# Two chained transformer layers on one core: input norm and quantisation pieces at other steps, other banks and slots at both ends of the program

## The edit

Input statistics and norm of the next sample stand at steps 24 and 25 instead of 27 and 28, and behind the step's maxima and copies instead of ahead of them; its transposes (`XTURN`) stand at 27 instead of 30. The first two pieces of the quantisation of the second layer's input stand in the window loop (at steps 23 and 24). The first pass takes score steps 0 to 7 of the next pass into slots 41 to 48 (it had steps 0 and 1 in slots 49 and 51; later passes keep these). In the last pass (`alone`) the window scores, their transposes, the values' sums, the Gelu layer's fourth chunk and the gates use the idle banks of the first layer as second buffers, with waits one turn later.

```diff
-NORM, XTURN, WEIGHTS = 27, 30, 28
+NORM, XTURN, WEIGHTS = 24, 27, 28
 EARLY = {FIRST + 16: 0, FIRST + 18: 1}
+BEGIN = {FIRST + 2 * NT + k: k for k in range(GS_)}
...
+        self.alone = self.second and not self.main
+        self.early = {} if not self.ahead else EARLY if self.main else BEGIN
+        self.begun = 0 if not self.main else len(EARLY) if index > 1 else len(BEGIN)
...
+    def score_banks(self, q):
+        return BR[0:2] if self.alone and q % 2 else BL1[0:2]
+    def turn_bank(self, v):
+        return BR[2] if self.alone and v % 2 else BL1[2]
+    def value_bank(self, w):
+        return (BO, BR[3])[w % 2] if self.alone else BL1[w % 2]
+    def hidden_bank(self, c):
+        return BR[0] if self.alone and c == 3 else BL1[c % 3]
+    def gate_banks(self, t):
+        return BR[t % 2 * 2:t % 2 * 2 + 2] if self.alone else BL1[0:2]
...
# quantise: with two parts each part of the first reduction has a piece of its own
-                if c.stop < k:
+                if parts > 1:
                     yield
...
# VectorE, layer0
-                        if plan.ahead and n == NORM:
-                            dv.wait_ge(s.x_loaded, past.x_loaded + 16)
-                            stats(0, X).then_inc(s.ln_var, 1)
-                        if plan.ahead and n == NORM + 1:
-                            dv.wait_ge(s.ln_rstd, past.ln_rstd + 1)
-                            normed(0, X, XN).then_inc(s.ln_done, 1)
-                            if plan.index == 0:
-                                tables()
...
                         yield MID
+                        if plan.ahead and n == NORM:
+                            dv.wait_ge(s.x_loaded, past.x_loaded + 16)
+                            stats(0, X).then_inc(s.ln_var, 1)
+                        if plan.ahead and n == NORM + 1:
+                            dv.wait_ge(s.ln_rstd, past.ln_rstd + 1)
+                            normed(0, X, XN).then_inc(s.ln_done, 1)
+                            if plan.index == 0:
+                                tables()
...
# VectorE, layer1, window loop over q
                         yield
+                        if q == PAIRS:
+                            xq = quantise(dv, ch, XN1[:, :, :], QB, QA, XS)
+                            next(xq)
+                        elif q == PAIRS + 2:
+                            next(xq)
                         yield
...
-                    xq = quantise(dv, ch, XN1[:, :, :], QB, QA, XS)
-                    next(xq)
-                    for _ in range(5):
+                    for _ in range(4):
                         yield
                         if next(xq, OVER) == OVER:
                             dv.sem_inc(s.xq_ready, 1)
+                    yield
...
# TensorE, layer1, window loop over q
-                            else:
+                            elif not plan.alone:
                                 pe.wait_ge(s.s1_sub, past.s1_sub + q)
-                            if q >= 5 and q % 2 == 1:
+                            elif q >= 2:
+                                pe.wait_ge(s.s1_sub, past.s1_sub + q - 1)
+                            if not plan.alone and q >= 5 and q % 2 == 1:
                                 pe.wait_ge(s.ce_ready, past.ce_ready + (q - 3) // 2)
...
-                            if v >= 1:
+                            if v >= 1 and not plan.alone:
                                 pe.wait_ge(s.p1t_ready, past.p1t_ready + v)
+                            elif v >= 2:
+                                pe.wait_ge(s.p1t_ready, past.p1t_ready + v - 1)
...
# TensorE, layer1, gates
-                        else:
+                        elif not plan.alone:
                             pe.wait_ge(s.fh_ready, past.fh_ready + t)
+                        elif t >= 2:
+                            pe.wait_ge(s.fh_ready, past.fh_ready + t - 1)
```

More of the change, by code:

```diff
@@ L166, in plans @@
     for i, plan in enumerate(passes):
-        for n in range(len(EARLY) if plan.main else 0, SLOTS_A):
+        for n in range(plan.begun, SLOTS_A):
             plan.claim(n)
-            if n in EARLY and plan.ahead:
-                passes[i + 1].claim(EARLY[n])
+            if n in plan.early:
+                passes[i + 1].claim(plan.early[n])
     return passes
@@ L320, in q_steps @@
         def q_steps(parts):
-            return 6 * parts - 1
+            return 6 * parts
         def program(layer0, layer1, setup=None):
@@ L344, in program @@
                     tail = setup()
-                n = len(EARLY) if plan.main else 0
+                n = plan.begun
                 while head is not None or tail is not None:
@@ L657, in layer1 @@
                             act.activation(PTS[:, v % 2, :, :, :],
-                                           PS[:, b2_, :].rearrange("p (r j q) -> p r j q", r=2, q=P),
+                                           PS[:, plan.turn_bank(v), :].rearrange("p (r j q) -> p r j q", r=2, q=P),
                                            ACT.Copy).then_inc(s.p1t_ready, 1)
@@ L670, in layer1 @@
                         act.wait_ge(s.ff1_psum, past.ff1_psum + c + 1)
-                        act.activation(GT[:, c, :], PS[:, BL1[c % 3], :], ACT.Gelu, bias=B1[:, c:c + 1])\
+                        act.activation(GT[:, c, :], PS[:, plan.hidden_bank(c), :], ACT.Gelu, bias=B1[:, c:c + 1])\
                             .then_inc(s.gelu_done, 1)
@@ L685, in layer1 @@
                             act.wait_ge(s.fh_ready, past.fh_ready + t - 1)
-                        act.activation(TG1[t % 2][:, 0:IF], PS[:, b0_, 0:IF], ACT.Tanh, scale=0.5)\
+                        act.activation(TG1[t % 2][:, 0:IF], PS[:, plan.gate_banks(t)[0], 0:IF], ACT.Tanh, scale=0.5)\
                             .then_inc(s.ftanh_done, 1)
@@ L923, in layer1 @@
                         if q < PAIRS:
-                            sc = PS[:, b0_:b0_ + 2, 0:QUAD * WIN].rearrange("p r (a k) -> p r a k", k=WIN)
+                            first = plan.score_banks(q)[0]
+                            sc = PS[:, first:first + 2, 0:QUAD * WIN].rearrange("p r (a k) -> p r a k", k=WIN)
                             mx = MX1[:, i, :, :]
@@ L946, in layer1 @@
                             dv.wait_ge(s.o1_psum, past.o1_psum + 2 * v + 2)
-                            o = PS[:, BL1[v % 2], OCOL:OCOL + 8 * 18].rearrange("p (j d) -> p j d", d=9)
+                            o = PS[:, plan.value_bank(v), OCOL:OCOL + 8 * 18].rearrange("p (j d) -> p j d", d=9)
                             ch.link(dv.reciprocal(RC1[:, v % 2, :], o[:, :, HD]))
@@ L980, in layer1 @@
                         dv.wait_ge(s.ftanh_done, past.ftanh_done + t + 1)
-                        ch.link(dv.scalar_tensor_tensor(FH[:, t, :], TG1[i][:, 0:IF], 1.0, PS[:, b0_, 0:IF],
+                        ch.link(dv.scalar_tensor_tensor(FH[:, t, :], TG1[i][:, 0:IF], 1.0,
+                                                        PS[:, plan.gate_banks(t)[0], 0:IF],
                                                         ALU.add, ALU.mult))
                         dv.wait_ge(s.fup_psum, past.fup_psum + t + 1)
-                        dv.scalar_tensor_tensor(FH[:, t, :], FH[:, t, :], 0.5, PS[:, b1b, 0:IF],
+                        dv.scalar_tensor_tensor(FH[:, t, :], FH[:, t, :], 0.5, PS[:, plan.gate_banks(t)[1], 0:IF],
                                                 ALU.mult, ALU.mult).then_inc(s.fh_ready, 1)
@@ L1228, in layer1 @@
                                     rows = slice(32 * (r0 + r), 32 * (r0 + r) + 32)
-                                    last = pe.matmul(PS[WIN * bk:WIN * bk + WIN, BL1[r], 0:QUAD * WIN],
+                                    last = pe.matmul(PS[WIN * bk:WIN * bk + WIN, plan.score_banks(q)[r], 0:QUAD * WIN],
                                                      QP[rows, 0, cols], KP[rows, :, cols], start=True, stop=True)
@@ L1235, in layer1 @@
                             pe.wait_ge(s.p1_exp, past.p1_exp + v + 1)
-                            if v >= 1:
+                            if v >= 1 and not plan.alone:
                                 pe.wait_ge(s.p1t_ready, past.p1t_ready + v)
+                            elif v >= 2:
+                                pe.wait_ge(s.p1t_ready, past.p1t_ready + v - 1)
                             for r in range(2):
                                 for a2 in range(2):
-                                    last = pe.transpose(PS[:, b2_, (2 * r + a2) * P:(2 * r + a2 + 1) * P],
+                                    last = pe.transpose(PS[:, plan.turn_bank(v), (2 * r + a2) * P:(2 * r + a2 + 1) * P],
                                                         PX[:, v % 2, r, 2 * a2:2 * a2 + 2, :]
@@ L1248, in layer1 @@
                             pe.wait_ge(s.p1t_ready, past.p1t_ready + v + 1)
-                            pe.wait_ge(s.s1_sub, past.s1_sub + min(q + 1, PAIRS))
+                            if not plan.alone:
+                                pe.wait_ge(s.s1_sub, past.s1_sub + min(q + 1, PAIRS))
```

(18 more changed lines are left out.)

## The program it belongs to

```python
xn = _layernorm(x)
s = _L0_attn_ref(xn, ...)       # 16 query heads over 4 key/value heads of 64; q and k: rms norm, rope; full softmax
g = _silu(_L0_ffn_ref(xn, ...)) # router: top 2 of 4 groups, top 4 of 16 experts; dense mlp of all experts + shared
x = x + s * g
xn = _layernorm(x)
s = _L1_attn_ref(xn, ...)       # layer norm, 16 heads of 8, windows of 64 at a stride of 32 blended, proj,
                                # residual, layer norm, gelu mlp of 512, residual
g = _silu(_L1_ffn_ref(xn, ...)) # fp4 blockwise quantise x and weights, gate and up to 352, silu, quantise h, down
return x + s * g

def fp4_quant_dequant(x):       # blocks of 16 along the last axis
    scale = jnp.maximum(jnp.max(jnp.abs(xb), -1, keepdims=True) / 6.0, 1e-12)
    idx = jnp.searchsorted(_MID, jnp.abs(xb / scale))
    return _GRID[idx] * jnp.sign(xb / scale) * scale
```

## Baseline

| what | value |
|---|---|
| median of 3 runs | 3738.11 us |
| profiled execution, its time | 3734.76 us |
| profiled execution, its span | 3732.3 us |
| TensorE matmul busy | 3378.3 us, 91% |
| VectorE busy | 2572.1 us, 69% |
| ScalarE busy | 2277.3 us, 61% |
| GpSimd busy | 977.5 us, 26% |
| mean granted TensorE clock | 0.969 |
| share of the ending chain: TensorE, VectorE, issue, ScalarE | 60%, 25%, 7%, 7% |

### Profiler output for the unedited kernel

The page is one execution under the profiler, slowest core; times in us unless marked ns, Lnnn a source line. Parts: engine busy times, 40 slices in busy tenths (PEclk is TensorE's granted clock), DMA queues, the critical chain, the costliest instruction groups (busy, mean ns, idle before and its releaser), DMA issues.

```text
span 3732.3 us, 81365 instructions
## 1 busy us (share of the span) xinstructions
PE 3378.3 (91%) x29449; PEld 2262.8 (61%) x29449; DVE 2572.1 (69%) x5677; ACT 2277.3 (61%) x7121; POOL 977.5 (26%) x1246
## 2 busy tenths in 40 slices
PE   6989899998989989998998999989899898999975
PEld 3556665665656666665665656656565665656644
DVE  6567776767776677676767777677676767767654
ACT  5667575665756656575665756657566565756622
POOL 4140503205050140503305041150502305042010
PEclk8999999999999999999999999999999999999976
DMA  2000000000000000000000000000000000000000
GB/s 69 16 15 2 29 5 24 10 9 25 2 24 10 21 13 2 30 4 24 10 8 26 2 24 10 16 18 2 24 10 24 10 5 29 2 24 7 13 15 4
DMA packets 53336, 57.49 MB, mean 15 GB/s; under 512 B 8848, under 2 KB 35280, under 8 KB 52944
## 3 DMA queue, kind: packets, MB, share of 16 engines
q1 hardware_dynamic: 52944, 52.30, 4.7%
HBM read 47.56 MB, written 4.72 MB: 14 GB/s over the span
## 4 chain that ended last, share of the span: by engine, by line
PE 60%; DVE 25%; issue 7%; ACT 7%; POOL 2%; DMA 0%; SPq 0%; DVEq 0%; ACTq 0%; POOLq 0%
PE PS L1081 12%; PE PS L1088 10%; PE PS L1106 9%; PE PS L1255 4%; PE PS L1229 4%; DVE NMX L824 4%; PE PS L1240 3%; PE PS L1138 2%; DVE ATT L844 2%; ACT SQ L596 2%; PE PS L1175 2%; DVE ATT L846 2%; ACT ATT L561 2%; PE PS L1293 2%; DVE KP L313 2%
## 5 line engine op out<-in xcount | busy, mean ns | idle before, releaser
L561 ACT ACTIVATE ATT<-PS,NMX 128x512 f32<-128x512 f32 x1024 | 694.9, 683 | 523.9 <-DVE NMX L824 522.1
L824 DVE TENSOR_REDUCE NMX<-PS 128x1 f32<-128x512 f32 x1024 | 650.5, 677 | 371.2 <-PE PS L1081 371.1
L1088 PEld LDWEIGHTS PS<-ID,ATT 128*128 128x128 f32 x4096 | 440.6, 141 | 379.6 <-issue 379.6
L1081 PE MATMUL PS<-QKT 64*128 64x512 f32 x2048 | 591.9, 653 | 74.8 <-ACT ATT L561 63.1
L491 POOL COPY GSIL<-REC 128x512 f32<-128x512 f32 x128 | 78.8, 615 | 1848.9 <-DVE REC L821 1848.9
L1088 PE MATMUL PS<-ID,ATT 128*128 128x128 f32 x4096 | 561.0, 280 | 0.0
L1106 PE MATMUL PS<-ATT,VE 128*64 128x128 f32 x8192 | 554.7, 277 | 3.3 <-DVE CXT L816 3.3
L1106 PEld LDWEIGHTS PS<-ATT,VE 128*64 128x64 f32 x8192 | 438.8, 137 | 59.0 <-issue 55.4
L569 ACT ACTIVATE ATT<-PS 128x512 f32<-128x512 f32 x768 | 428.8, 598 | 0.0
L596 ACT ACTIVATE SQ<-PS 128x64 f32<-128x64 f32 x1280 | 268.9, 235 | 147.5 <-PE PS L1138 147.5
L649 ACT ACTIVATE WATT<-WATT 128x512 f32<-128x512 f32 x256 | 161.6, 631 | 245.0 <-DVE WATT L937 153.2
(11 more groups left out here) (189 smaller groups left out, 5718.1 us busy)
## 6 DMA issues: line engine op xcount, KB each, us to landing
X<-in_x SPq DMA_DIRECT2D x32, 256.0 KB, 3.0
X<-weights SPq DMA_DIRECT2D x64, 128.0 KB, 2.9
XN<-weights SPq DMA_DIRECT2D x64, 128.0 KB, 2.9
GSIL<-weights SPq DMA_DIRECT2D x64, 128.0 KB, 2.9
R<-weights SPq DMA_DIRECT2D x64, 128.0 KB, 2.9
out<-X1B SPq DMA_DIRECT2D x16, 256.0 KB, 2.4
WQKV<-in_wqkv SPq DMA_DIRECT2D x1, 768.0 KB, 6.9
WG<-in_wg_t SPq DMA_DIRECT2D x1, 576.0 KB, 4.8
```

What stands on the lines that cost most here:

```text
L561: act.activation(PR[:, u % NP, :], PS[:, plan.bank("scores", u), :], ACT.Exp, bias=NMX[:, u:u + 1], accum_out=SUM[:, u:u + 1]).then_inc(s. ...
L824: dv.tensor_reduce(NMX[:, u:u + 1], PS[:, plan.bank("scores", u), :], AX.X, ALU.max, negate=True).then_inc(s.neg_max, 1)
L1081: pe.matmul(PS[:, banks[half], :], QKT[rows, g, j % 2, t * P:(t + 1) * P], QKT[rows, g, 2, :], start=True, stop=True).then_inc(s.s_psum, 1)
L1088: last = pe.transpose(PS[:, bank, k * P:(k + 1) * P], PR[:, v % NP, k * P:(k + 1) * P], ID[:, :])
```

## Measured

The kernel now needs 0.65% less time.

The kernel after takes 3712.93 us (median of 4 runs, 3708.73 to 3714.88) against 3737.74 us before (median of 4 runs): 24.8 us less, ratio 0.9935 with a 95% interval of 0.9923 to 0.9946. The forecast was 3681 us with a range of 3648 to 3715: the direction and the range hold, but the gain is 44% of the 57 us forecast. The profiled execution has a span of 3706.9 us, TensorE busy for 3353.5 us (90%), a mean granted clock of 0.981 (0.969 before).

The account below looks back on a forecast made before the run. The prediction took TensorE (91% busy) to bound the kernel almost throughout, with gaps at three places. Savings of 26 us (steady passes), 6 us (start) and 25 us (end) sum to 57 us, giving 3681 us, range 3648 to 3715.

Parts of the forecast that it names:

- Steady passes: 15 passes: pieces moved to steps 23 to 27 remove 60% of TensorE's 2.91 us idle, 1.7 us each, 26 us in all.
- Start: First passes: six score steps moved save 21 us plus about 5 us of emptied slots, less 20 us given back; net 6 us.
- the doubled slot: Projection slots taking a moved score step: about 2.45 us should become 5, eight times, giving back 20 us.
- Last pass: Window loop, edge windows and gate loop: second banks save 14 us, more if the clock returns; 25 us counted.
- a returning clock: Window loop: denser work restores 2.4 GHz, period about 2 us, 30 us or more saved; held likelier, 25 us counted for late rise.
- the second case: End of the program: the clock stays low and the second banks alone save 14 us.
- The double buffering: Window loop: two score and turn banks remove gaps, about 0.45 us times 16 from a 3.73 us period.
- The worst case that the forecast named: Whole kernel: doubled slots of 9 us (+26), delayed score steps (+15), low clock (-14): +27 us, 3765 us; slower given 0.03.
- the delay of the score steps: Steady passes, worst case: moved pieces hold up the score steps by 1 us a pass, +15 us.

## Afterwards

### Why the prediction was right in direction and wrong in size

The main cause of the measured time: the change is the sum of large parts of opposite sign. A new wait of TensorE on GpSimd, once in each steady pass, took back most of what the moved work gave. With nothing changed but the order of two GpSimd pieces (the copy of the reciprocal row sums ahead of the norm's reciprocal root) the kernel took 3656.21 instead of 3712.93 us; the stall is worth 56.7 us, more than twice the gain that was measured (24.8 us). With only the norm's statistics put back ahead of the maxima the stall went too, at 3659.99 us.

That the time came out inside the forecast range is luck. A cost of 53 us and a gain of 38 us in the steady passes were both missing from the sum and largely cancelled. Without the extra piece of the quantisation, on which the forecast did not count, the kernel took 3748.18 us, outside the range.

**Steady passes, forecast 26 us saved by filling 60% of TensorE's idle time at steps 27 and 28: 11.1 us came, and the step that failed is the cost of the move, put at nothing.** The forecast took steps 23 to 27 as free because VectorE pauses there, and read VectorE's queue alone. The norm's statistics feed GpSimd, which takes them in program order, ahead of the copy of the reciprocal row sums, and step 24 is one of the steps with such a copy while step 27 is not. With the statistics behind the maxima TensorE waited 2.6 us, and in ten of 14 passes the granted clock then fell to its lower level (0.54 over 3.7 us in the pass read), which cost another 1.6 us: 53.1 us over 14 passes, 3.8 us each. The Trainium skill, page "PSUM — Partial Sum Buffer", section "Engine vs sequencer instructions", says that the queues of ScalarE, VectorE and GpSimd are strictly first in, first out. By that rule a copy whose data are ready cannot pass a root that waits, and the trace agrees: the data were ready at 3261.27 us, the copy began at 3266.20, right behind the root. The norm moved alone made the kernel 25.2 us slower (3762.12 us).

Without the stall the steady passes gain 64.2 us, 4.6 us each where 1.7 were forecast. Where the forecast looked, its term was sound: steps 26 to 30 took 31.8 us before and 29.9 after, 1.8 us less. Its reason was loose, since the row that it called "without a pause worth the name" has VectorE busy 16.03 of 20 us. The norm moved alone already gives 1.7 us of this, so the quantisation pieces moved into the window loop are worth next to nothing there. The transposes of the quantised input, which the change also puts one piece earlier on TensorE, were not tried by themselves.

The rest comes later in the pass, where the forecast had no term. The larger part is the extra piece in the two-part quantisation, which stood in the diff. It let a rope product start behind a reduction alone instead of behind a reduction and three small operations; undoing it alone gave 3748.18 us, 35.3 us more, 2.3 us in each steady pass. It takes away most of two waits of 2.2 and 2.3 us in the projection slots, and with them the stretches of lower clock there: between 300 and 3400 us the trace before has 26 stretches at the lower clock, the trace after 10 (behind the stall), that with the mended GpSimd order none. The forecast looked at the steps named in the change and not at slots 38 to 50, where VectorE was at least as full (18.54 of 20 us busy from 3352 to 3372 us before the change).

**Start, forecast 6 us saved: wrong, nothing was gained.** With only the two ends of the program changed (3722.00 us) the first sample ended at 237.3 us against 237.5. The term that was mis-sized is the doubled slot, a projection and a score step of the next pass in one: it was set at 5 us and took 5.85 us in half of the eight slots, 6.0 in the mean. In the kernel before, the same slots take 2.3 us in the mean with a projection alone (at a granted clock of 0.79) and a score step takes 3.45, together 5.75: the trace shows no gain from the overlap. What binds the doubled slots was not tried. TensorE alone is busy 24.2 us from 44.4 to 74.8 us, 4.7 us in each 5.85, so 5 us would have left it almost no idle time. In the kernel after the first sample even ends 2.7 us later, since that pass has the stall at step 24 too (3.0 us).

**Last pass, forecast 25 us with a returning clock, held the likelier, and 14 us without: the second case came.** The pass is 14.0 us shorter with the ends changed alone and 15.1 us in the kernel after. The double buffering works as forecast: the period of the window loop fell from 3.73 to 3.08 us, 0.65 us where 0.45 was forecast, and TensorE has no gap left. But the clock stayed low: from 3617 to 3627 us TensorE was busy 10.00 of 10.00 us at a granted clock of 0.50. The forecast took denser work to be likely enough. The Trainium skill, page "TensorE: Matmul & The Clock Gate", section "What's actually happening", says that the default is throttled, and that activity releases the throttle. Taken as busy time, that rule would have brought the loop to 2.4 GHz, and the trace does not agree over 30 us without a gap. What keeps the clock low in this loop was not tried and stays open.

**The worst case that the forecast named** (doubled slots of 9 us, score steps held up by the moved pieces, a low clock) had the delay of the score steps at +15 us; it was larger, 53 us, and came through another engine.

### What to carry to other kernels

When a producer moves to another step, list for each engine that consumes its result what stands behind the wait in that engine's order, and who waits for that; here an engine busy for 27% of the time held up the one busy for 90%. Long chains of small operations between two waits of the critical engine should be cut into pieces as small as the slack of the slot: one `yield`, a piece cut in two, was worth 35 us. Parts of one change can be large and opposite, so read the gain by stretches of the trace, not from the total; a total inside the forecast range does not show that the parts were right.

### What was not expected of the hardware

- A stall of TensorE of 2.6 us often cost more than its length: in ten of 14 passes the granted clock fell to the lower level behind it, and two score steps took 13.5 instead of 11.9 us (9.2 us without the stall).
- Full busy time did not bring the upper clock: the window loop of the last pass ran for 30 us (3607 to 3637) at 100% busy and a clock of 0.50, while in the doubled slots of the first pass TensorE was busy 33.37 of 45 us (74%) at 1.00.
